# Moving the eviction of the transposed layernorm tile from ScalarE to VectorE

**Trace summary.** How to read it: one execution, slowest core, us unless ns; L and a number is a source line. 1 busy time by engine, 2 the same in 40 slices (tenths; PEclk the granted TensorE clock), 3 DMA queues, 4 the chain that set the end, 5 groups by cost and what they waited for, 6 DMA issues and landing times.

```text
span 1984.7 us, 20612 instructions; the slowest of 8 cores (1964.1 to 1984.7 us)
## 1 busy us (share of the span) xinstructions
PE 1290.7 (65%) x5238; PEld 482.6 (24%) x5238; DVE 687.1 (35%) x1269; ACT 495.6 (25%) x914; POOL 216.7 (11%) x226
## 2 busy tenths in 40 slices
PE   4613245126676622437997998898814499999998
PEld 0111122110021100212332333333302233333333
DVE  0332322342124613323334333233443333333433
ACT  0031312320056324334332432233132210000000
POOL 0002020022355772000000000000000000000000
PEclk9855557557875655656998999899956699999999
DMA  9506050059988774000111111111100012211114
GB/s 285 152 0 190 13 159 1 0 180 292 300 254 239 221 223 157 1 0 22 43 64 64 39 47 64 43 64 64 64 0 1 0 64 77 72 64 64 64 65 191
DMA packets 90437, 193.99 MB, mean 98 GB/s; under 512 B 14184, under 2 KB 14248, under 8 KB 90328
## 3 DMA queue, kind: packets, MB, share of 16 engines
q1 hardware_dynamic: 64848, 130.64, 21.8%
q10 hardware_dynamic: 16648, 33.60, 5.5%
q0 software_dynamic: 8832, 28.45, 3.6%
HBM read 155.92 MB, written 36.70 MB: 97 GB/s over the span
## 4 chain that ended last, share of the span: by engine, by line
PE 57%; DVE 13%; issue 11%; ACT 9%; DMA 9%; DVEq 1%; ACTq 0%; POOL 0%; SPq 0%; POOLq 0%
PE ps L948 14%; PE ps L915 13%; PE ps L930 12%; DMA stage<-wmod 5%; PE ps L1086 4%; PE ps L550 3%; PE ps L1029 3%; ACT h1b L536 3%; DVE h1b L540 2%; DVE h1b L543 2%; PE ps L451 2%; DVE st_sm L503 2%; DMA q_aug<-bbf 2%; PE ps L704 2%; PE ps L605 1%
## 5 line engine op out<-in xcount | busy, mean ns | idle before, releaser
L948 PE MATMUL ps<-down_bf,act_e 128*128 128x512 bf16 x1152 | 288.0, 384 | 34.7 <-PE ps L948 12.8
L915 PE MATMUL ps<-hT,gate_bf 128*128 128x512 bf16 x1152 | 284.9, 392 | 20.1 <-ACT r_t L884 13.8
L550 PE MATMUL ps<-ident,h1b 128*128 128x128 f32 x256 | 69.1, 424 | 320.1 <-DVE h1b L543 320.1
L930 PE MATMUL ps<-hT,up_bf 128*128 128x512 bf16 x1152 | 274.1, 381 | 1.5 <-PE ps L915 0.7
L938 DVE TENSOR_TENSOR act_e<-ps,silu_s 128x512 bf16<-128x512 f32 x144 | 99.6, 692 | 418.7 <-PE ps L930 370.6
L957 DVE SCALAR_TENSOR_TENSOR x_res<-ps,comb,x_res 128x512 f32<-128x512 f32 x256 | 192.2, 751 | 146.8 <-PE ps L948 143.2
L924 ACT ACTIVATE silu_s<-ps 128x512 bf16<-128x512 f32 x144 | 86.1, 598 | 516.6 <-PE ps L915 516.4
L1091 ACT ACTIVATE pT<-ps 128x512 bf16<-128x512 f32 (+3 forms) x320 | 159.4, 533 | 158.3 <-PE ps L1086 145.6
L915 PEld LDWEIGHTS ps<-hT,gate_bf 128*128 128x128 bf16 x1152 | 113.0, 100 | 168.7 <-issue 46.5
L948 PEld LDWEIGHTS ps<-down_bf,act_e 128*128 128x128 bf16 x1152 | 96.5, 97 | 221.2 <-issue 144.4
L930 PEld LDWEIGHTS ps<-hT,up_bf 128*128 128x128 bf16 x1152 | 112.9, 98 | 142.9 <-issue 11.0
(11 more groups left out here) (117 smaller groups left out, 829.0 us busy)
## 6 DMA issues: line engine op xcount, KB each, us to landing
stage<-wmod ACTq DMA_DIRECT2D x96, 256.0 KB, 11.2
gate_bf<-wc_g SPq DMA_DIRECT2D x72, 256.0 KB, 4.7
up_bf<-wc_u SPq DMA_DIRECT2D x72, 256.0 KB, 3.5
down_bf<-wc_d SPq DMA_DIRECT2D x72, 256.0 KB, 3.4
pc_in<-w_gate SPq DMA_DIRECT2D x64, 256.0 KB, 6.2
pc_in<-w_up SPq DMA_DIRECT2D x64, 256.0 KB, 4.3
pc_in<-w_down SPq DMA_DIRECT2D x32, 512.0 KB, 4.0
wc_g<-pc_o POOLq DMA_DIRECT2D x36, 256.0 KB, 4.7
```

What stands on the lines that cost most here:

```text
L550: tok = P.op("t", lambda e, dc=dc, u=u, pt=pt: e.transpose(pt[:, 128 * u:128 * (u + 1)], h1b[:, 128 * dc:128 * (dc + 1)], ident32[:]), rd= ...
L915: tok = P.op("t", lambda e, buf=buf, hc=hc, qc=qc, dc=dc, psg=psg: e.matmul(psg[:, :], gate_bf[:, buf, dc, 128 * hc:128 * (hc + 1)], hT[:, ...
L930: tok = P.op("t", lambda e, hc=hc, qc=qc, dc=dc, psu=psu: e.matmul(psu[:, :], up_bf[:, dc, 128 * hc:128 * (hc + 1)], hT[:, dc, 512 * qc:51 ...
L948: tok = P.op("t", lambda e, i=i, dch=dch, hc=hc, psd=psd: e.matmul(psd[:, :], act_e[:, hc, 128 * i:128 * (i + 1)], down_bf[:, hc, 512 * dc ...
```

**Starting point.**

| what | value |
|---|---|
| time, median of 3 (lowest to highest) | 1986.12 us (1983.04 to 2022.21) |
| the profiled execution: time, span of the slowest core | 1986.46 us, 1984.7 us |
| busy: PE, DVE, ACT, POOL | 65%, 35%, 25%, 11% |
| chain that ended last: PE, DVE, issue, ACT, DMA | 57%, 13%, 11%, 9%, 9% |
| of it, layernorm lines: PE L550, ACT L536, DVE L540, DVE L543 | 3%, 3%, 2%, 2% |
| L556, the copy to `hT` (ACT): number, busy, mean | 64, 37.6 us, 587 ns |

**Reference program.**

```python
def _layernorm(x, axis=-1, eps=1e-5):
    m = jnp.mean(x, axis=axis, keepdims=True)
    v = jnp.var(x, axis=axis, keepdims=True)
    return (x - m) / jnp.sqrt(v + eps)
...
mod = (_silu(L0_c) @ L0_wmod).reshape(L0_c.shape[0], 6, 1, -1)
sa, ca, ga, sb, cb, gb = (mod[:, 0], mod[:, 1], mod[:, 2], mod[:, 3], mod[:, 4], mod[:, 5])
...
h = _layernorm(x, axis=-1) * (1 + ca) + sa
x = x + ga * _L0_attn_ref(h, L0_attn_wq, L0_attn_wk_down, L0_attn_wv_down, L0_attn_wk_up, L0_attn_wv_up, L0_attn_wo)
h = _layernorm(x, axis=-1) * (1 + cb) + sb
x = x + gb * _L0_ffn_ref(h, L0_ffn_W_g, L0_ffn_W_gate, L0_ffn_W_up, L0_ffn_W_down, L0_ffn_W_shared_gate, L0_ffn_W_shared_up, L0_ffn_W_shared_down)
return x
```

**Change tried.** The copy of a transposed half from PSUM to `hT` is issued on VectorE as `tensor_copy` instead of on ScalarE as `copy`. Its place in the order of the program, its data and its semaphores' meaning stay as they were.

```diff
@@ -553,7 +553,7 @@
                                 rd=[b_hh, b_cst32], wr=([b_p] if u == 0 else ()),
                                 inc=(u == 3), reg=False)
                         P.reg_group(tok, rd=[b_hh, b_cst32], wr=[b_p])
-                        P.op("s", lambda e, i=i, half=half, pt=pt: e.copy(
+                        P.op("v", lambda e, i=i, half=half, pt=pt: e.tensor_copy(
                             hT[:, half * 4:half * 4 + 4, 128 * i:128 * (i + 1)],
                             pt[:, 0:512].rearrange("p (a b) -> p a b", a=4)),
                             rd=[b_p], wr=[b_hT[i]])
```

**Estimate beforehand.** The prediction took the layernorm loop's serial round trip between engines, none of them full, as the bound. Moving the copy saves 0.61 us on each of 56 halves, 34 us: 1986 - 34, about 1952 us, range 1930 to 1980.

**Outcome.** The kernel now needs 2.4% less time.

The kernel became faster: a median of 1937.6 us (8 runs, 1933.61 to 1940.0) against 1985.73 us for the kernel before beside it, a ratio of 0.9761 with a 95% interval of 0.9746 to 0.9776. That is 48 us, where 34 had been forecast. Some runs fall into a slower state, in which a part of the chip has a lower granted clock; two of the eight runs of the kernel before did (2022.21 and 2028.42 us), without them its median is 1984.4 us and the gain 47 us, and the ratio and the medians further down leave such runs out.

The account below looks back on a forecast made before the run.

Parts of the forecast that it names:

- a serial round trip: Layernorm loop: no engine full; each half passes ScalarE, VectorE, TensorE, ScalarE before the next begins, 4.48 us apart.
- the 0.69 us of a cast of the same shape: Layernorm loop: the copy on VectorE takes about 0.69 us, like VectorE's cast out of PSUM.
- 56 of 64 halves: Layernorm groups: first half of each of 8 groups still waits for its normalization; 56 gain 0.61 us each, 34 us.
- nothing outside the loops would absorb the gain: Around the layernorm loops: every engine's work is emitted after them, so nothing beside them absorbs the 34 us.
- 3.87 us, so 0.6 less for each half: Layernorm loop, copy on VectorE: 1.85 + 1.23, copy about 0.69, 0.1 to the next multiply; 3.87 us per half.
- multiply and add to the transposes 1.85: Layernorm loop: the way through multiply and add to the transposes stays at 1.85 us.
- transposes to copy 1.23: Layernorm loop: the way from the transposes to the copy stays at 1.23 us.
- 0.1 to the next multiply: Layernorm loop on VectorE: 0.1 us to start the next multiply, from the gap between multiply's end and add.
- the one round of 4.48 us: Layernorm loop before: one normalization to the next, 0.92 + 1.85 + 1.23 + 0.48 us.
- The way to a slower time that had been named: First attention half: granted clock falls from 0.65 to 0.5, some 56 us at most, about 2007 us; slower overall 0.04.

**Why the prediction was right in its cause and too small in its size.**

**The main cause.** The loop handles half a tile (512 features) at a time, eight such halves in a group. Each engine works through its list in order. In ScalarE's list the copy of one half stood ahead of the normalization of the next, and the copy had to wait for the transposes. So VectorE waited in every half for a normalization that could have been done long before, 167.5 us in all. With the copy in VectorE's list ScalarE runs ahead, and that wait falls to 5.0 us. VectorE now has the copies in its place (44.3 us) and waits for the transposes ahead of them (91.4 us), so only a part is gained: a half takes 3.54 us instead of 4.42, which over the 56 steps from half to half inside the groups is 48.9 us, for a measured gain of 48 us. Two runs show that this is the cause and not the engine. With the copy left on ScalarE and only its list reordered, normalization ahead of copy, the kernel took 1857.3 us, 127 us less than before. With the copy on VectorE but the normalization made to wait for it, the kernel took 1996.6 us, 12 us more than before.

The Trainium skill, "PSUM — Partial Sum Buffer", section "Engine vs sequencer instructions", says that the queues of ScalarE and VectorE are strictly first in, first out. These traces agree: reordering one list, with the same instructions on the same engines, moved the time by 127 us.

**Right: the path and its terms.** The prediction put the loop as a serial round trip, took the normalization out of it, and let the copy in at the 0.69 us of a cast of the same shape; the copy measured 692 ns. It counted 56 of 64 halves as gaining, all but the first of each group; these 56 steps lost 48.9 us. It held that nothing outside the loops would absorb the gain, and the mean span fell by 47.7 us. That this came out so closely is in part luck: outside the loops one stretch became 7.1 us shorter and the others 8.2 us longer, neither of them foreseen.

**Wrong in size: the step "3.87 us, so 0.6 less for each half".** This was the time of one half with the copy on VectorE, added up from rows of the kernel before: multiply and add to the transposes 1.85, transposes to copy 1.23, copy 0.69, and 0.1 to the next multiply. The changed loop measured 3.53 us in the timeline. Two terms had been taken over from the round trip before as if they could not change:

- From copy to next multiply, 0.69 + 0.1 = 0.79 us had been assumed, by the gap between two instructions that depend on each other. The multiply does not depend on the copy and starts 0.61 us after it, before the copy's 0.69 us are over. When the multiply was made to wait for the copy, the step became 0.80 us and the loops 10.7 us longer. That is most of the 14 us by which the gain exceeded the forecast.
- From the add to the transposes, 1.05 us had been carried over; it measured 0.94. Before, the transposes waited for three semaphores: the add's on VectorE, the earlier copy's on ScalarE, and TensorE's own. After, copy and add are on the same engine, and one wait covers both: the change does take a semaphore wait away, though its semaphores had been described as keeping their meaning. With a third wait added back, for a normalization long since done, the step was 1.05 us again and the loops 5.0 us longer.

The start of the copy after the transposes, 1.20 us where 1.23 was assumed, adds little. Against this stands that the one round of 4.48 us read before the change was a little longer than the mean of 4.42. Because of this size the prediction gave 0.60 to a time within 2% and only 0.36 to the gain of over 2% that came.

The Trainium skill, "VectorE: DVE Perf Modes", section "The DRAIN you can't avoid", reports copies that took the same time with a semaphore after each as with one after the last, and says that an instruction that is not held starts earlier. Here the second half agrees, with 0.61 us; the first does not carry over: the wait made it 0.80 us, and the measurement decides.

**Not happened.** The way to a slower time that had been named, a lower granted clock in the first attention half, did not come: 0.66 after, 0.65 before.

**What to carry to other kernels.**

When engines pass a tile round and each stands idle in turn, look at which instruction stands behind which in each engine's list, above all behind one that waits; here a producer behind a consumer's wait made the loop serial although there were two buffers. Try the order first, which here was worth 127 us with no work moved, before moving work to another engine, which was worth 48 and only because it freed the order. When a changed loop is added up, go by gaps between instructions that have the same dependence as in the new order, and count the semaphores that an instruction waits for.

**What the runs showed of the hardware that was not expected.**

- A wait already satisfied is not free: from add to transposes 0.84 us with one semaphore (1432.19 to 1433.03 in the timeline after, the second half of a group, where nothing earlier holds the bank), 0.94 with two, 1.05 with three.
- The stretch from the last group of the first layernorm to the second layernorm, as a mean of the 8 cores, was 329.4 us before and 329.2 with the order alone changed, but 320.4 to 323.4 in the four kernels with the copy on VectorE. In the changed kernel ScalarE issues the loads of `wmod` for this stretch from 421.30 us on, 6.9 us ahead of the last copy of the group (428.24); before it issued them at 447.19, with that copy (447.11). This fits the 7 us, but no run isolated it. Why the other stretches between and around the groups grew by 8.2 us in sum was not tried.
